# A two-layer graph network over one dense adjacency matrix: a third accumulator set, blocks taken early, byte tallies, and a cast ahead of a tanh

## What was changed

1. The order of the first sweep: `row_blocks` replaces `sweep_columns`. Nine blocks with two products are visited in an earlier row: (2,0) and (3,0) in row 1; (3,1), (4,0), (4,1) in row 2; (4,2), (5,0), (5,1), (5,2) in row 3. Up to three rows are then open, and row `r` uses `banks[r % 3]`, where the third set is `side`, which holds the third aggregation in the second sweep.
2. Block (7,6) is visited first for its first-hop product, and after block (7,7) again for its second-hop product, from the ring; the products of row 7's tanh stand within that second visit.
3. The tally of each row is a byte array of its own, kept through both sweeps. A finished row is cast to bf16 by ScalarE (`cast_tally`) and summed by TensorE in the second sweep only: 8 groups of counting matmuls in place of 15. The cast stands ahead of the tanh of the same row on ScalarE.
4. The weights come in by 8 transfers with a semaphore for each matrix in place of 10 under one; the first product waits for two of them, the bias has a semaphore of its own, and the preparation of the second group moves into the first block of the stream.

```diff
+EARLY = {1: [(2, 0), (3, 0)], 2: [(3, 1), (4, 0), (4, 1)], 3: [(4, 2), (5, 0), (5, 1), (5, 2)]}
+def row_blocks(row, nb):
     if row == 0:
+        return [(0, col) for col in range(1, nb)] + [(0, 0)]
+    before = {block for r in range(1, row) for block in EARLY.get(r, [])}
+    single = [(row, col) for col in range(row + 1, nb)]
+    double = [(row, col) for col in range(row) if (row, col) not in before] + EARLY.get(row, [])
+    double.sort(key=lambda block: block[1])
+    blocks, single = single[:2], single[2:]
+    if row > 1 and (row, 0) not in before:
+        blocks, double = double[:1] + blocks, double[1:]
+    while single or double:
+        blocks += single[:1] + double[:1]
+        single, double = single[1:], double[1:]
+    return blocks + [(row, row)]
...
-        tally = [sb(f"tally{n}", [P, 2 * BLK], BF16) for n in range(2)]
+        tally = sb("tally", [P, NB, 2 * BLK], U8)
+        tally_bf = sb("tally_bf", [P, 2 * BLK], BF16)
...
+        banks = [acc[0], acc[1], side]
...
-            def counts(n, key):
-                pe.wait_ge(counted, PAIRS * TALLY[key] + PAIRS)
+            def counts(r):
+                pe.wait_ge(tally_cast, NB - r)
+                if r < LAST:
+                    pe.wait_ge(count_read, LAST - r)
...
-            pe.wait_ge(weights_in, 11 * 16)
+            pe.wait_ge(w0_in, 2 * 16)
             prepare_products(0)
-            prepare_turn(1)
-            prepare_products(1)
             for i, col in enumerate(FIRST):
                 ahead = {}
-                if i + 2 < NB:
+                if i == 0:
+                    ahead = {1: lambda: prepare_turn(1), 3: lambda: prepare_products(1)}
+                elif i == 1:
+                    ahead = {0: lambda: prepare_turn(2), 1: lambda: prepare_products(2),
+                             2: lambda: prepare_turn(3), 3: lambda: prepare_products(3)}
+                elif i + 2 < NB:
                     ahead = {1: lambda: prepare_turn(i + 2), 3: lambda: prepare_products(i + 2)}
-                pe.wait_ge(cat_kept, 2 * (i + 1))
+                pe.wait_ge(cat_kept, 2 * i + 1 if i < 2 else 2 * (i + 1))
...
+                for i, (r, col) in enumerate(row_blocks(row, NB)):
+                    pair = banks[r % 3]
+                    fresh = r not in opened
+                    opened.add(r)
+                    if fresh and r > 2:
+                        pe.wait_ge(agg2_kept, 2 * (r - 2))
+                    if col >= r or (r, col) == (LAST, LAST - 1):
+                        emit = first(pair, fresh)
+                    elif (r, col) == (1, 0):
+                        emit = apart(pair, True)
                     else:
+                        emit = both(pair, fresh)
...
-            x1_products(LAST)
+            stream((0, LAST, LAST - 1), second(banks[LAST % 3]), {2: lambda: x1_products(LAST)})
             own_part(LAST)
...
-            stream((1, LAST - 1, LAST), first(one, True))
+            stream((1, LAST - 1, LAST), first(one, True), {1: lambda: counts(LAST)})
...
+            def cast_tally(r):
+                act.wait_ge(counted, PAIRS * TALLY[CLOSES[r]] + PAIRS)
+                if r < LAST:
+                    act.wait_ge(counts_done, LAST - r)
+                nc.scalar.copy(tally_bf[:, :], tally[:, r]).then_inc(tally_cast, 1)
             for r in range(LAST, -1, -1):
                 q = LAST - r
+                cast_tally(r)
                 if r == LAST:
                     nc.scalar.activation(act_t[F:P, :], acc[r % 2][0][F:P, :], ACT.Tanh).then_inc(half_ready, 1)
...
-    nc = bacc.Bacc("TRN2", target_bir_lowering=False, num_devices=1)
+    nc = bacc.Bacc("TRN2", target_bir_lowering=False, num_devices=1, dynamic_dma_scratch_size=2048)
```

More of the change, by code:

```diff
@@ L6 @@
 BF16 = mybir.dt.bfloat16
+U8 = mybir.dt.uint8
 ALU = mybir.AluOpType
@@ L20 @@
 W3 = 3 * F
-def sweep_columns(row, nb):
-    upper = list(range(row + 1, nb))
+EARLY = {1: [(2, 0), (3, 0)], 2: [(3, 1), (4, 0), (4, 1)], 3: [(4, 2), (5, 0), (5, 1), (5, 2)]}
+def row_blocks(row, nb):
     if row == 0:
[L27 to L35, removed]
+        return [(0, col) for col in range(1, nb)] + [(0, 0)]
[10 more added lines that the diff above has]
+    return blocks + [(row, row)]
 def last_blocks(nb):
@@ L54, in load_order @@
     last = nb - 1
-    blocks = [(0, row, col) for row in range(nb) for col in sweep_columns(row, nb)]
+    blocks = [(0, *block) for row in range(nb) for block in row_blocks(row, nb)]
     blocks += [(1, last - 1, last), (1, last - 2, last), (1, last, last), (1, last - 3, last), (1, last - 2, last - 1)]
@@ L75, in is_counted @@
         return col <= row if sweep == 0 else col > row
-    TALLY = {key: n for n, key in enumerate(key for key in ORDER if is_counted(key))}
+    COUNTED = [key for key in ORDER if is_counted(key)]
+    TALLY = {key: n for n, key in enumerate(COUNTED)}
+    OPENS = {row: next(key for key in COUNTED if key[1] == row) for row in range(NB)}
+    CLOSES = {row: next(key for key in reversed(COUNTED) if key[1] == row) for row in range(NB)}
     COLUMN = {key: n for n, key in enumerate(key for key in ORDER if key[0] == 1 and key[2] <= key[1])}
@@ L113, in gnn_program @@
         rstd = sb("rstd", [P, KT])
-        tally = [sb(f"tally{n}", [P, 2 * BLK], BF16) for n in range(2)]
+        tally = sb("tally", [P, NB, 2 * BLK], U8)
+        tally_bf = sb("tally_bf", [P, 2 * BLK], BF16)
         degree = sb("degree", [P, NB * KT])
         minus_half = sb("minus_half", [P, NB * KT])
[L117 to L120, removed]
+        w0 = sb("w0", [P, 2, P])
+        w1 = sb("w1", [P, P + F])
         w3 = sb("w3", [P, P])
+        w0a, w0x, w1a, w1x = w0[:, 0], w0[:, 1], w1[:, 0:P], w1[:, P:P + F]
         bias = sb("bias", [P, F])
@@ L129, in gnn_program @@
         side = [pb(f"side{n}", [P, HALF]) for n in range(2)]
+        banks = [acc[0], acc[1], side]
         ring_full = [sem(f"ring_full{s}") for s in range(RING)]
         x_in = [sem(f"x_in{g}") for g in range(NB)]
-        weights_in = sem("weights_in")
+        w0_in = sem("w0_in")
+        w1_in = sem("w1_in")
+        w3_in = sem("w3_in")
+        bias_in = sem("bias_in")
         out_stored = sem("out_stored")
@@ L158, in gnn_program @@
         counted = sem("counted")
+        tally_cast = sem("tally_cast")
         count_read = sem("count_read")
@@ L219, in second, with apart @@
                 return emit
-            def apart(pair):
-                one, two = first(pair), second(pair, True)
+            def apart(pair, fresh):
+                one, two = first(pair), second(pair, fresh)
                 def emit(col, n, s, k):
@@ L249, in to_nodes @@
                 for m in range(QT):
-                    mm = nc.tensor.matmul(prod[:, m * P:(m + 1) * P], src[:, m * P:(m + 1) * P], weights[:, :],
+                    mm = nc.tensor.matmul(prod[:, m * P:(m + 1) * P], src[:, m * P:(m + 1) * P], weights,
                                           start=True, stop=True, skip_group_check=True)
                 mm.then_inc(prod_done, 1)
-            def counts(n, key):
-                pe.wait_ge(counted, PAIRS * TALLY[key] + PAIRS)
+            def counts(r):
+                pe.wait_ge(tally_cast, NB - r)
+                if r < LAST:
+                    pe.wait_ge(count_read, LAST - r)
                 for k in range(KT):
@@ L258, in counts @@
                         lo = s * BLK + k * P
-                        mm = nc.tensor.matmul(prod[:, place(k):place(k) + 1], tally[n % 2][:, lo:lo + P], ones[:, :],
+                        mm = nc.tensor.matmul(prod[:, place(k):place(k) + 1], tally_bf[:, lo:lo + P], ones[:, :],
                                               start=(s == 0), stop=(s == 1), skip_group_check=True)
@@ L273, in prepare_products @@
                     pe.wait_ge(cat_kept, 2 * i)
-                nc.tensor.matmul(side[0][:, :], w0x[:, :], feat_t[:, :], start=True, stop=True, skip_group_check=True)
+                nc.tensor.matmul(side[0][:, :], w0x, feat_t[:, :], start=True, stop=True, skip_group_check=True)
                 to_nodes(feat_t, w0a)
             def x1_products(row):
-                pair = acc[row % 2]
+                if row == 0:
+                    pe.wait_ge(w1_in, 4 * 16)
+                pair = banks[row % 3]
                 pe.wait_ge(act_ready, row + 1)
                 pe.wait_ge(cat_kept, 2 * NB + row)
-                if row > 0:
-                    pe.wait_ge(count_read, row)
-                nc.tensor.matmul(pair[1][0:F, :], w1x[F:P, :], act_t[F:P, :], start=(row == 0), stop=False,
+                nc.tensor.matmul(pair[1][0:F, :], w1x[F:P], act_t[F:P, :], start=(row == 0), stop=False,
                                  skip_group_check=True)
-                nc.tensor.matmul(pair[0][F:P, :], w1x[0:F, :], act_t[0:F, :], start=(row == 0), stop=False,
+                nc.tensor.matmul(pair[0][F:P, :], w1x[0:F], act_t[0:F, :], start=(row == 0), stop=False,
```

(116 more changed lines are left out.)

## The program it belongs to

```python
deg = maximum((adj != 0).sum(-1), 1) ** -0.5
h = relu(layernorm(x))
for k in range(2):                                   # two hops
    h = tanh(concatenate([adj @ h, h], axis=1) @ W0[k])
x = x + h
h = relu(layernorm(x))
x = x + relu((h - deg[:, None] * (adj @ h)) @ W1 + b)
```

## Baseline

| | value |
|---|---|
| median of 3 runs | 1451.93 us |
| profiled execution, its own time | 1453.13 us |
| its span | 1451.3 us |
| TensorE busy | 1410.7 us (97%) |
| VectorE busy | 705.3 us (49%) |
| ScalarE busy | 62.5 us (4%) |
| loaded from HBM | 539.16 MB, 373 GB/s over the span |
| granted TensorE clock, mean | 0.996 |

### Its profile

The page is one execution under the profiler, slowest core; times in us unless marked ns, Lnnn a source line. Parts: engine busy times, 40 slices in busy tenths (PEclk is TensorE's granted clock), DMA queues, the critical chain, the costliest instruction groups (busy, mean ns, idle before and its releaser), DMA issues.

```text
span 1451.3 us, 12040 instructions
## 1 busy us (share of the span) xinstructions
PE 1410.7 (97%) x5056; PEld 558.4 (38%) x5056; DVE 705.3 (49%) x503; ACT 62.5 (4%) x110; POOL 37.6 (3%) x25
## 2 busy tenths in 40 slices
PE   4999999999999999999999999999999999999997
PEld 2333233343333443444433443444433443333332
DVE  5322431625455746938915653835726915544234
ACT  1210000000000000000000000000000000000000
POOL 2100000000000000000000000000000000000020
PEclk9999999999999999999999999999999999999999
DMA  9999999998996986967964999989999999999998
GB/s 371 420 421 403 422 387 421 392 422 368 400 421 268 421 343 259 422 245 291 384 250 160 423 393 369 397 340 423 361 358 421 393 333 422 422 422 405 407 421 338
DMA packets 77030, 542.07 MB, mean 373 GB/s; under 512 B 9392, under 2 KB 9392, under 8 KB 11440
## 3 DMA queue, kind: packets, MB, share of 16 engines
q1 hardware_dynamic: 76032, 541.10, 92.0%
q10 hardware_dynamic: 944, 0.20, 0.1%
HBM read 539.16 MB, written 2.10 MB: 373 GB/s over the span
## 4 chain that ended last, share of the span: by engine, by line
PE 92%; DMA 6%; ACTq 0%; DVE 0%; issue 0%; ACT 0%; DVEq 0%
PE acc L192 72%; PE side L192 16%; DMA ring<-in_adj 5%; PE prod L250 2%; PE turned L244 1%; DMA bias<-in_b 1%; PE side L274 1%; PE acc L283 1%; PE prod L259 1%; ACTq L618 0%; ACT cat L612 0%; DVE square L524 0%; DVE centred L521 0%; DVE square L518 0%; DVE xres L527 0%
## 5 line engine op out<-in xcount | busy, mean ns | idle before, releaser
L192 PE MATMUL acc<-ring,cat 128*128 128x512 f32 (+1 forms) x3296 | 1090.9, 596 | 7.7 <-DMA ring<-in_adj 5.9
L192 PEld LDWEIGHTS acc<-ring,cat 128*128 128x128 f32 (+1 forms) x3296 | 430.0, 164 | 640.6 <-issue 623.7
L464 DVE SCALAR_TENSOR_TENSOR tally<-ring,tally 128x2048 bf16<-128x2048 f32 x241 | 552.5, 2292 | 248.7 <-DMA ring<-in_adj 235.4
L192 PE MATMUL side<-ring,cat 128*64 128x512 f32 x1152 | 257.3, 596 | 1.3 <-DMA ring<-in_adj 1.3
L192 PEld LDWEIGHTS side<-ring,cat 128*64 128x64 f32 x1152 | 78.8, 137 | 155.5 <-issue 151.5
L512 DVE TENSOR_TENSOR partial<-partial,side 128x512 f32<-128x512 f32 x35 | 24.1, 688 | 161.1 <-PE side L192 161.1
L670 POOL TENSOR_TENSOR rstd<-var,minus_half 128x8 f32<-128x8 f32 x16 | 26.2, 1639 | 1338.4 <-DVE var L443 1338.4
L490 DVE TENSOR_TENSOR pre<-acc,partial 64x512 f32<-64x512 f32 x14 | 9.6, 689 | 104.6 <-PE acc L192 104.4
L482 DVE TENSOR_TENSOR pre<-acc,partial 64x512 f32<-64x512 f32 x16 | 11.0, 688 | 95.7 <-PE acc L192 95.5
L449 DVE SCALAR_TENSOR_TENSOR node<-centred,rstd 128x512 f32<-128x512 f32 x16 | 11.1, 693 | 45.7 <-PE turned L244 32.1
L461 DVE TENSOR_SCALAR tally<-ring 128x2048 bf16<-128x2048 f32 x15 | 18.4, 1224 | 29.3 <-DMA ring<-in_adj 29.1
(11 more groups left out here) (48 smaller groups left out, 193.8 us busy)
## 6 DMA issues: line engine op xcount, KB each, us to landing
ring<-in_adj SPq DMA_DIRECT2D x512, 1024.0 KB, 12.3
xres<-in_x SPq DMA_DIRECT2D x8, 256.0 KB, 15.2
out<-xres SPq DMA_DIRECT2D x8, 256.0 KB, 16.5
w0a<-in_w ACTq DMA_DIRECT2D x2, 16.0 KB, 6.3
w0x<-in_w ACTq DMA_DIRECT2D x2, 16.0 KB, 7.8
w1a<-in_w ACTq DMA_DIRECT2D x2, 16.0 KB, 7.5
w<-in_w ACTq DMA_DIRECT2D x2, 16.0 KB, 8.9
w1x<-in_w ACTq DMA_DIRECT2D x2, 16.0 KB, 9.7
```

Of the source, the lines that this page charges most:

```text
L192: return nc.tensor.matmul(out, weights, ring[:, n % RING, s, half * HALF:(half + 1) * HALF], start=start, stop=False, skip_group_check=True)
L464: nc.vector.scalar_tensor_tensor(out=dst[:, :], in0=tiles, scalar=0.0, in1=dst[:, :], op0=ALU.not_equal, op1=ALU.add).then_inc(counted, 1)
```

## Measured

The edit saved 1.3% of the run time.

The changed kernel takes 1433.61 us (median of 4 runs, 1433.37 to 1433.87); the kernel before takes 1451.68 us beside it. The ratio is 0.9871, with a 95% interval of 0.9860 to 0.9883: 18.1 us less.

A forecast was written before the change was run, and what follows sets the result against it. TensorE was taken to set the time, with loads starving it in blocks with one product. From 1451.9 us, 16, 3.4 and 6 came off and 3 went back: about 1430 us, range 1423 to 1440.

The forecast's parts named there:

- a lower clock that it feared behind the cast: After row 7, behind TensorE's wait for the cast: perhaps a lower clock again, counted within the 3 us back.
- Loads as the limit of the first rows: Rows 0 and 1: blocks with one product starve TensorE, loads run at full rate anyway, row 1 can't end before about 190 us.
- Start and starvation together, 16 us: Rows 0 to 2: earlier stream start and nine blocks moved up; of 18 us, 16 counted as gained.
- The waits in rows 1 and 2: Starvation of TensorE by loads in rows 1 and 2, about 8 us, to be filled by nine blocks with two products.
- Row 7's wait, 6 us: End of row 7: second pass over block (7,6) fills the wait for the tanh; with slow matmuls behind it, 6 us gained.
- Counting, 3.4 us: Tallies: counting products fall from 15 groups to 8 at 0.49 us each, 3.4 us gained.
- The cast, 3 us back: Row 7: cast ahead of the tanh makes TensorE wait 1.5 to 2.5 us, perhaps at a lower clock; 3 us lost.
- The way to a slower time: Rows 4 to 7: two held ring blocks and the early blocks starve TensorE, three 10 us stretches, about 1460 us; slower 0.04.

## Review

### Why the prediction was right in direction and total, and which of its terms were off

The main cause of the measured gain of 18.1 us is that the loads hardly hold TensorE up any more in the first three rows, because nine blocks with two products, moved up, stand between the blocks with one. With no block taken early, the changed kernel took 1444.42 us, 10.8 more, and TensorE waited 11.3 us for the ring instead of 1.7 in the first 300 us. The earlier start is worth 4.5 us together with these blocks and 0.8 without them.

The prediction was 1430 us in a range of 1423 to 1440, and 1433.61 was measured. Its main mechanisms held; the size of its largest term did not, and a lower clock that it feared behind the cast did not come. That the total came within 4 us is in part luck: the largest term was 4.4 us too large, and the one counted against it, the cast, 1.8.

- **Loads as the limit of the first rows: held.** The prediction said that a block with one product (7 us of TensorE, 10 us of loading) starves TensorE, that one with two (13.9 us) lets the loads run ahead, and that the early start would not all come back. The stream started 12 us earlier than before. Putting the late start back cost 4.5 us with the early blocks and 0.8 without; without them the lead of the early start shrank in the traces from 5.1 us at row 0 to 2.0 at row 1. A further sign came by chance: in the run with row 7's cast moved behind the tanh, the first eight matmuls of the stream took 1.94 us instead of 3.68, but TensorE waited more for loads, and row 1's products came at 199.02 us, not before the 198.94 of the changed kernel. Between 28 and 196 us the loads ran at 420 to 421 GB/s. The Trainium skill (DMA: Bandwidth & Descriptors, Measured) has 425 GB/s for one transfer of 16 MB, issued from GpSimd, into one core. The trace, with loads of 1 MB queued behind each other, agrees within 1%.
- **Start and starvation together, 16 us: the term that was too large.** With the late start put back and no block taken early, the kernel took 1445.24 us, 11.6 more, and in the trace the products of row 5 came 13.0 us later. The prediction divided 77.6 MB by the rate of the loads and let row 1 end near 190 us. In the trace it ends at 195.0. The last load of row 1 landed at 192.0 us, 2 us later than the count of bytes has it: its sixteen parts came in over the 3.7 us up to then. The other 3 us are TensorE's own work. It waited for loads up to 97.6 us, in the first block of row 1, and from there to 195.0 it worked without a listed wait, so the blocks moved up filled row 1 a little more than full. An end 5 us later than forecast is about the 4.4 us by which the term was too large; no run moved that end alone. The waits in rows 1 and 2, which the prediction put at 8 us, were 5.9 in the trace of the kernel before.
- **Row 7's wait, 6 us: about right.** With block (7,6) applied in one pass, so that nothing filled the wait for row 7's tanh, the kernel took 5.0 us more. In its trace the turn from the end of row 7 to its tanh's products cost 4.5 us: 2.85 of idle time and 1.6 for slower matmuls, at a granted clock of 0.50 from 745.0 to 748.3 us. In the kernel before the clock stood at 0.50 from 760.9 to 767.6 us, and there the same turn cost 5.9 us: from row 6's products to the transpose behind row 7 it took 123.4 us and the changed kernel 118.0, where the latter holds 1.5 of waiting for the cast and the former two counting groups of 0.49. The Trainium skill (TensorE: Matmul & The Clock Gate, What's actually happening) says that "the default state is throttled, and activity releases the throttle"; the trace agrees, as behind the idle time the clock stood at 0.50 and, with TensorE at work again, at 1.00 from 748.4 us on.
- **Counting, 3.4 us: about right.** Seven groups of counting matmuls issued a second time cost 2.7 us, at 0.40 us each behind another group; alone a group takes 0.49, and seven make 3.4.
- **The cast, 3 us back: twice too much.** It takes 1.90 us and made TensorE wait 1.51 us, inside the 1.5 to 2.5 forecast, but the lower clock that the prediction added did not come: the granted clock of the 12 us from there on was 1.00. With the cast behind the tanh that wait disappeared and the kernel took 1432.42 us, 1.2 less, a difference that is not clear of the spread of its runs.
- **The way to a slower time**, two blocks held in the ring starving rows 4 to 7, did not happen: from 300 us to the end of the first sweep the trace lists no wait of TensorE for a load.

The terms measured by undoing one part each, 11.6 + 5.0 + 2.7 to 3.4 - 1.2, make 18.1 to 18.8 us against 18.1 measured. What every run kept, such as the byte tallies by themselves and the smaller DMA scratch, was not tried alone; the sum leaves it little. The prediction's 16 + 6 + 3.4 - 3 made 22.4.

### What to carry to other kernels

Where cheap and dear visits to equally large loads alternate by phase, reorder the work so that each stretch needs as much engine time as its loads take; starting the engine earlier gives next to nothing while the loads set the end of the stretch (0.8 us here, 4.5 with the blocks moved up). A count of bytes says when data has been moved, not when the last load lands nor when the engine is through with it (190, 192 and 195 us here). A piece of work that is ready anyway, like a second pass over a block still in the buffer, is worth more than its idle gap when it also keeps the clock up (5.0 us against 2.85 here). Queue an off-path conversion behind the instruction that the bottleneck engine waits for, not ahead of it.

### What the runs showed of the hardware that was not expected

- Behind an idle gap of 2.17 us the granted clock stood at 0.50, from 745.0 to 748.3 us with block (7,6) in one pass and from 760.9 to 767.6 us in the kernel before; behind a gap of 1.51 us it stayed at 1.00.
- The first eight matmuls of the stream took 3.68 us where later ones take 1.87. The clock column reads 1.00 there, but that trace has no record of the clock before 21.3 us. In the run with row 7's cast moved, whose record begins at 14.8 us, the first eight, at 15.98 us, took 1.94. So a kernel can begin with slow matmuls that the column does not show, and the same early start does not always meet them.
- One load of 1 MB lands in sixteen parts; those of the last load of row 1 came in over 3.7 us, while a whole load lands every 2.49 us. Why they spread so far is open.
- On VectorE an update of a byte tally takes 2292 ns and the opening of one 1227 ns, against 2292 and 1224 in bf16: the narrower type costs nothing and gains nothing.
- ScalarE's cast of 2048 bytes to bf16 takes 1898 ns, its copy of 512 values 590 ns: 0.85 ns for each further value, worked out between these two different operations.
